# Attention scores of the 64-wide heads: from full-height matmuls on stacked operands to pairs of 64-row matmuls

## The diff under test

Two heads share one set of partitions: QH and QL hold the high and the low part of Q with one head of a pair in partitions 0 to 63 and the other in 64 to 127, and KH and KL hold the keys' parts in both halves. A score tile now holds one block of 128 keys for both heads of a pair (two banks, one for each head), summed from four products of 64 rows each: high by high, high by low, low by high, and the shift, which comes from one bf16 tile MT for all four heads. The tile that was two blocks of keys of one head becomes one block of two heads; the count of SA and PA tiles stays 8 each. The estimate PA becomes two 64-row matmuls of the high parts. The split of Q is one copy on ScalarE and one subtraction on VectorE at full height. Two ring tiles for qA become one, and two for mA become none: the shift is made of four transposing matmuls, not sixteen, in bank 7.

```diff
+        QH = sb("QH", [P, 2, SEQ], F32R)
+        QL = sb("QL", [P, 2, SEQ], F32R)
+        KH = sb("KH", [P, SEQ], F32R)
+        KL = sb("KL", [P, SEQ], F32R)
+        MT = sb("MT", [P, SEQ], BF16)
+        selA = sb("selA", [P, 2, KT, P], BF16)
...
# ScalarE
                     elif kind == "qA":
-                        p = use[1]
-                        for q in range(2):
-                            s.copy(QS[0:64, 2 * p + q, :], t[64 * q:64 * q + 64, 0, :]).then_inc(s_QS, 1)
-                        act.wait_ge(s_QS, it * 4 + (2 * p + 6))
-                        s.copy(QA[0:64, 2 * p:2 * p + 2, :], QS[0:64, 2 * p:2 * p + 2, :].bitcast(F32)).then_inc(s_QAh, 1)
+                        s.copy(QH[:], t).then_inc(s_QH, 1)
...
                     elif kind == "mA":
-                        s.copy(QS[64:96, 2 * use[1]:2 * use[1] + 2, :], t[64:96]).then_inc(s_shA, 1)
+                        act.wait_ge(s_mtA, it + 2)
+                        s.copy(MT[:], ps[:, 7, :]).then_inc(s_shA, 1)
...
# TensorE
                     if kind == "SA":
                         _, j, h = use
-                        for q in range(2):
-                            kt = 2 * h + q
-                            t.matmul(tile[:, q, :], KAh[:, kt * P:(kt + 1) * P], QA[:, j, :], start=True, stop=False)
-                            mm = t.matmul(tile[:, q, :], KS[0:96, kt * P:(kt + 1) * P], QS[0:96, j, :], start=False, stop=True)
+                        pair, keys = j // 2, slice((2 * h + j % 2) * P, (2 * h + j % 2 + 1) * P)
+                        both = [(tile[:, i, :], slice(64 * i, 64 * i + 64)) for i in range(2)]
+                        for dst, rows in both:
+                            t.matmul(dst, KH[rows, keys], QH[rows, pair, :], start=True, stop=False)
+                        for dst, rows in both:
+                            t.matmul(dst, KH[rows, keys], QL[rows, pair, :], start=False, stop=False)
+                        for dst, rows in both:
+                            t.matmul(dst, KL[rows, keys], QH[rows, pair, :], start=False, stop=False)
+                        for dst, rows in both:
+                            mm = t.matmul(dst, selA[rows, pair, 2 * h + j % 2, :], MT[rows, :], start=False, stop=True)
...
                     elif kind == "PA":
                         _, j, h = use
-                        for q in range(2):
-                            k = 2 * h + q
-                            mm = t.matmul(tile[:, q, :], QA[:, j, k * P:(k + 1) * P], KAh[:], start=True, stop=True)
+                        for i in range(2):
+                            rows = slice(64 * i, 64 * i + 64)
+                            mm = t.matmul(tile[:, i, :], QH[rows, h, j * P:(j + 1) * P], KH[rows, :], start=True, stop=True)
                     elif kind == "mA":
-                        for j in range(2):
-                            for q in range(QT):
-                                mm = negated_rows(tile[:, j, :], maxA[:, q, 2 * p + j, :], q)
+                        for q in range(QT):
+                            mm = negated_rows(ps[:, 7, :], maxA[:, q, :], q)
+                        mm.then_inc(s_mtA, 1)
...
# VectorE
                     elif kind == "qA":
-                        for q in range(2):
-                            dve.wait_ge(s_QS, it * 4 + (2 * p + q + 5))
-                            v.tensor_tensor(QA[64:128, 2 * p + q, :], t[64 * q:64 * q + 64, 0, :],
-                                            QS[0:64, 2 * p + q, :].bitcast(F32), ALU.subtract).then_inc(s_QA, 1)
+                        dve.wait_ge(s_QH, it + 2)
+                        v.tensor_tensor(QL[:], t, QH[:].bitcast(F32), ALU.subtract).then_inc(s_QL, 1)
```

## What the kernel has to compute

```python
# layer 0 attention "A": 16 heads of 64, 4 key/value heads, keys in chunks of 64, softmax inside each chunk
q = (x @ w_q.T).reshape(B, S, NH, HD).transpose(0, 2, 1, 3)      # B=4, S=512, NH=16, HD=64
k = (x @ w_k.T).reshape(B, S, NKV, HD).transpose(0, 2, 1, 3)     # NKV=4, repeated 4 times
...
scores = jnp.einsum('bhqd,bhckd->bhcqk', q, kc) * scale          # C = 8 chunks
w = jax.nn.softmax(scores.astype(jnp.float32), axis=-1)
chunk_out = jnp.einsum('bhcqk,bhckd->bhcqd', w, vc)
sum_w = w.sum(axis=-1, keepdims=True)
combined = (chunk_out * sum_w).sum(axis=2)
out = combined / (sum_w.sum(axis=2) + 1e-09)
...
# beside it: attention "B" with 16 heads of 8, a routed MLP; then a second layer
```

## Where the time went without the edit

| what | value |
|---|---|
| median of 3 runs | 1148.71 us (1148.52 to 1151.1) |
| span of the profiled execution | 1146.7 us |
| TensorE (PE) busy | 983.8 us, 86% |
| weight loads (PEld) busy | 549.9 us, 48% |
| VectorE (DVE) busy | 741.9 us, 65% |
| ScalarE (ACT) busy | 563.0 us, 49% |
| mean granted clock of TensorE | 0.949 |
| one iteration of the loop (start of SA to start of SA, 481.90 to 533.92 us) | 52.0 us |

### One profiled run, no edit

The page is one execution under the profiler, slowest core; times in us unless marked ns, Lnnn a source line. Parts: engine busy times, 40 slices in busy tenths (PEclk is TensorE's granted clock), DMA queues, the critical chain, the costliest instruction groups (busy, mean ns, idle before and its releaser), DMA issues.

```text
span 1146.7 us, 14971 instructions
## 1 busy us (share of the span) xinstructions
PE 983.8 (86%) x4934; PEld 549.9 (48%) x4935; DVE 741.9 (65%) x973; ACT 563.0 (49%) x726; POOL 187.4 (16%) x304
## 2 busy tenths in 40 slices
PE   2799999999999999999999999999998317834883
PEld 2554545545454545545454545545453315623562
DVE  5767677776867677776867677776864502322675
ACT  3464737364555747374555647474644111212542
POOL 6010201101010202101010102111010061132234
PEclk9799999999999999999999999999999658976998
DMA  7000000000000000000000000000000430010000
GB/s 191 1 1 1 0 0 0 0 0 0 0 0 0 0 0 0 0 0 0 0 0 0 0 0 0 0 0 0 0 1 1 149 89 18 18 39 17 9 9 18
DMA packets 18611, 16.11 MB, mean 14 GB/s; under 512 B 2435, under 2 KB 15238, under 8 KB 18598
## 3 DMA queue, kind: packets, MB, share of 16 engines
q1 hardware_dynamic: 15030, 11.28, 3.4%
q0 software_dynamic: 1552, 3.74, 1.1%
q10 hardware_dynamic: 2016, 0.93, 0.3%
HBM read 10.70 MB, written 5.24 MB: 14 GB/s over the span
## 4 chain that ended last, share of the span: by engine, by line
PE 73%; DVE 9%; issue 6%; ACT 6%; POOL 3%; DMA 2%; SPq 1%; ACTq 0%; DVEq 0%; POOLq 0%; PEldq 0%
PE ps L881 10%; PE ps L822 6%; PE ps L890 6%; PE ps L832 5%; PE ps L823 5%; PE ps L863 5%; PE ps L921 5%; PE ps L897 4%; PE ps L841 3%; PE ps L903 3%; PE ps L911 2%; PE ps L937 2%; PE ps L982 2%; ACT eB L630 2%; PE ps L996 2%
## 5 line engine op out<-in xcount | busy, mean ns | idle before, releaser
L1164 DVE TENSOR_REDUCE maxA<-ps 128x16 bf16<-128x1024 f32 x128 | 156.5, 1222 | 62.6 <-PE ps L921 62.1
L1161 DVE TENSOR_REDUCE maxB<-ps 128x2 bf16<-128x1024 f32 x128 | 156.0, 1230 | 55.4 <-PE ps L832 55.0
L1169 DVE TENSOR_TENSOR eA<-eA,ps 128x1024 f32<-128x1024 f32 x128 | 152.7, 1217 | 22.4 <-PE ps L890 20.8
L627 ACT ACTIVATE eA<-ps 128x1024 f32<-128x1024 f32 x128 | 129.8, 1026 | 64.0 <-PE ps L823 63.9
L630 ACT ACTIVATE eB<-ps 128x1024 f32<-128x1024 f32 x128 | 122.9, 1027 | 12.3 <-PE ps L897 12.3
L881 PE MATMUL ps<-eA,VA 128*64 128x512 f32 x512 | 123.8, 605 | 0.0
L475 POOL TENSOR_SCALAR KBj<-KB,cst 128x512 fp32r<-128x512 f32 x64 | 48.5, 773 | 453.3 <-DVE KB L1200 453.3
L822 PE MATMUL ps<-QA,KAh 128*128 128x512 f32 x256 | 107.8, 421 | 1.6 <-DVE QB L1202 1.6
L823 PE MATMUL ps<-QS,KS 96*128 96x512 f32 x256 | 101.7, 397 | 0.0
L890 PE MATMUL ps<-cfl,spread 128*128 128x512 f32 x256 | 92.4, 452 | 4.9 <-DVE maxA L1164 4.4
L897 PE MATMUL ps<-QB,KBj 128*128 128x512 f32 x256 | 84.9, 425 | 13.3 <-DVE KS L1187 9.2
(11 more groups left out here) (212 smaller groups left out, 1448.4 us busy)
## 6 DMA issues: line engine op xcount, KB each, us to landing
eA<-in_L_ffn_w_dram SPq DMA_DIRECT2D x2, 1024.0 KB, 7.7
by_expert<-cw POOLq DMA_DIRECT2D x1, 1536.0 KB, 8.8
v_all<-by_expert SPq DMA_DIRECT2D x3, 512.0 KB, 5.4
expert_out<-eB SPq DMA_DIRECT2D x6, 256.0 KB, 2.3
acc<-_attn_hidden_states_dram SPq DMA_DIRECT2D x4, 256.0 KB, 6.1
out_dram<-acc SPq DMA_DIRECT2D x4, 256.0 KB, 2.3
cst<-in_constants_dram ACTq DMA_DIRECT2D x1, 512.0 KB, 4.4
eB<-in_L_attn_w_q_dram SPq DMA_DIRECT2D x1, 512.0 KB
```

The costliest lines, as they stand in the source:

```text
L627: s.activation(eA[:, j, 2 * h:2 * h + 2, :], t, ACT.Exp, scale=SCALE_A).then_inc(s_eA, 1)
L1161: v.tensor_reduce(maxB[:, 2 * h:2 * h + 2, 32 * j:32 * j + 1], t, AX_X, ALU.max).then_inc(s_maxB, 1)
L1164: v.tensor_reduce(maxA[:, 2 * h:2 * h + 2, j, 64:64 + NCH], t.rearrange("p q (c k) -> p q c k", c=NCH), AX_X, ALU.max).then_inc(s_maxA, 1)
L1169: v.tensor_tensor(e, e, t, ALU.mult).then_inc(s_wts, 1)
```

## A guess before measuring

TensorE was taken to bound the loop; scores, estimates and shift together saved 2.3 us of it an iteration, of which 1.85 us was kept after waiting, over 16 iterations 30 us: 1119 us, range 1100 to 1148.

## On the chip

New time over old: 1.0031, so close to no change.

The changed kernel takes 1152.51 us (median of 14 runs, 1148.43 to 1156.39) against 1148.62 us (14 runs): the ratio is 1.0031, 95% interval 1.0016 to 1.0045. It is slower by about 3.6 us, where 30 us faster were forecast.

A forecast was written before the change was run, and what follows sets the result against it.

The forecast's parts named there:

- the two row halves run at once: Score and estimate matmuls on TensorE: two 64-row halves of a pair run side by side, at 0.244 us a pair.
- The rival outcome: Row halves run one after the other: scores 7.5 us more an iteration, about 1256 us; slower by over 0.3% had chance 0.15.
- the scores would cost only 0.3 us more an iteration: Score matmuls on TensorE: 32 full-height matmuls become 32 pairs, each 0.01 us dearer, 0.3 us more an iteration.
- the halved estimates (PA) would save 1.8 us of TensorE: Estimates PA on TensorE: 16 matmuls at 0.235 us become 8 pairs at 0.244 us, 1.8 us less an iteration.
- half of this gain would become waiting for VectorE: Half of the PA tiles lie where VectorE is busy 6.59 of 7.00 us; there half the gain becomes waiting.
- the single shift tile and the shorter split copies save about 0.8 us of TensorE and a few tenths of idle time: Shift drops from two groups to half of one, 0.8 us less; fewer split copies near the chunk reciprocal may free idle time.

## Afterwards

### Why the prediction was wrong

The forecast was 1119 us, faster by 30; the kernel got slower by about 3.6 us (ratio 1.0031, interval 1.0016 to 1.0045). The main cause is the price of passing between full-height matmuls and 64-row tiles, which the sum left out. With the scores alone put back to full height, in the same number of matmul slots and with every step and wait kept (a kernel that leaves out the low parts and adds two heads together, good for its time alone), the kernel took 1122.0 us instead of 1152.5: by the ratios to the kernel before, the row halves of the scores cost 29 us.

- That the two row halves run at once was right. Pairs follow each other every 0.235 us, as full-height matmuls do; the forecast had allowed 0.244. The rival outcome, halves one after the other and 1256 us, did not come.
- That the scores would cost only 0.3 us more an iteration was the step that failed. The sum priced all 32 pairs at 0.244 us each, which holds only inside a run of pairs. The kernel has the 64-row score tiles (SA) in six groups an iteration, with full-height estimate tiles of attention B (PB) between, and each border costs: an SA tile with a PB tile takes 1.79 us where its parts need 1.41, and where the kernel before took 1.50, waits for VectorE included. At the border into PB the weight load starts 0.32 us after the last pair, with PB's own matmul and not with the one before, and so is not hidden. The stretch with SA and PB took 19.17 us an iteration, 1.46 more than the 17.71 of before; with the scores at full height it took 17.63. The Trainium skill has the rule, on the page "TensorEngine Tiling (Array Packing)", section "Key Properties": "Changing tiling mode (not just tile) drains the TensorE". The trace agrees in that no load starts early at these borders; the price here is 0.38 us in and out.
- That the halved estimates (PA) would save 1.8 us of TensorE was right in kind and at least three times too large, again for the borders: with the estimates put back to full height the time rose by 8 us, 0.5 to 0.6 us an iteration. Between two full-height tiles a PA pair even loses: with the tiles on both sides it took 1.76 us, at full height 1.59. Beside the column-tiled products with the values, where a border is paid in any case, it took 0.43 us instead of 0.66.
- That half of this gain would become waiting for VectorE was wrong. TensorE's idle time from B's shift to the first score fell from 1.21 to 0.59 us. The gain did not turn into a wait, it was spent as TensorE's own busy time, which rose from 983.8 to 997.5 us.
- That the single shift tile and the shorter split copies save about 0.8 us of TensorE and a few tenths of idle time an iteration was near in sum, but not in its parts. With scores and estimates both at full height, so that these and the new order of steps were left, the kernel took 1133.5 us, 0.9854 of before or 17 us; an iteration took 0.81 us less, of which 0.51 was idle time and 0.30 busy time of TensorE. How much of it is the shift and how much the copies was not tried apart.

The terms close: 17 us won by the shift and the copies, 8 us by the estimates' pairs, 29 us lost by the scores' pairs, together 4 us slower. As each price was taken between kernels of one set, what this tests is that it came out nearly alike both ways: 29 and 28 us for the scores, 8 and 9 for the estimates. The number of borders was tried alone as well: with the order changed so that SA tiles stand in four groups instead of six, and all work kept, the kernel took 1144.8 us, 8 us less than the changed kernel. That is the evidence that it is the borders, and not the 64-row matmuls themselves or their number, that cost.

What was not separated is how much of a border is the tiles running out and how much the load behind it; the runs show their sum.

### What to carry to other kernels

Count the borders between tile shapes, not only the matmuls: here a pair of 64-row matmuls cost one full-height slot, and one way in and out together 0.38 us, more than the 0.235 us that a pair saves. So half-height tiles pay where many stand in a row, or beside tiles that make a border in any case; if the work can be written at full height in the same number of slots, as the scores were before, leave it there. A busy engine with no new waits can still have lost time: compare the distances between starts over a whole round of tiles, and where they have grown, see whether the next weight load begins with the matmul before or only with its own.

### What the runs showed of the hardware that was not expected

The toll of a border was already to be read in the kernel before, at the border from tiled columns to full width. Its timeline of TensorE:

```profile
516.41 0.63 PE L921 MATMUL ps<-KAh,QA 128*128 128x512 f32 x2
516.88 0.62 PE L890 MATMUL ps<-cfl,spread 128*128 128x512 f32 x2
517.43 1.94 PE L881 MATMUL ps<-eA,VA 128*64 128x512 f32 x8
519.30 0.73 PE L890 MATMUL ps<-cfl,spread 128*128 128x512 f32 x2
519.87 0.62 PE L921 MATMUL ps<-KAh,QA 128*128 128x512 f32 x2
```

Two full-height matmuls take 0.47 us behind others of their kind (516.41 to 516.88), but 0.57 behind the 64-column tiles (519.30 to 519.87) and 0.55 ahead of them (516.88 to 517.43): about 0.2 us for a way in and out. The prediction used the eight passes of this very tile to argue that halves run at once, and did not use the distances beside them. Not every change of height costs: the 96-row matmuls of the kernel before stand between 128-row ones at the usual pace (starts at 536.44, 536.67 and 536.91).
